# A table of PSUM banks, spread diagonal blocks and later row transposes in a macaron attention kernel

## The edit

Three things change in the attention stage. The bank of a job comes from a table that is worked out when the kernel is built: a job that ACT takes is counted as holding its bank for 5 jobs, one that DVE reads for 2, and each job gets the bank that is counted free first. The diagonal blocks, which stood inside or ahead of the blocks of their own tile, are spread at even distances over the early and the late list. The transposes of the maxima come three units behind the unit of the last piece that they need, where they came two behind; and units with few columns get fewer jobs, since the weight of a unit with c columns is 24 + c in place of 96 + c. The number of jobs, their instructions and their sizes stay the same.

```diff
 LAST_CHUNKS = 8
 
 
-def pieces(t):
-
-    w, a = divmod(t, BT)
-    full = [("full", t, h, c) for h in range(GH) for c in range(w)]
-    before = len(full) * 3 // 4
-    return full[:before] + [("diagonal", t)] + full[before:] + [("beside", t, j) for j in range(a)]
-
-
-EARLY = [p for t in range(EARLY_T) for p in pieces(t)]
-LATE = [p for t in range(EARLY_T, QT) for p in pieces(t)]
+def pieces(tiles, diagonals_from):
+
+
+    diagonals = [("diagonal", t) for t in tiles]
+    others = [p for t in tiles for w, a in [divmod(t, BT)] for p in
+              [("full", t, h, c) for h in range(GH) for c in range(w)] + [("beside", t, j) for j in range(a)]]
+    every = (len(others) - FOLD_LAG - 2 - diagonals_from) / len(diagonals)
+    out = list(others)
+    for k in reversed(range(len(diagonals))):
+        out.insert(diagonals_from + round(k * every), diagonals[k])
+    return out
+
+
+COPIES, FOLD_LAG = 4, 5
+EARLY = pieces(range(EARLY_T), 0)
+LATE = pieces(range(EARLY_T, QT), LAST_CHUNKS + 1)
 PIECE_PARTS = WINS - 1 + BT
 DIAGONAL_PART = PIECE_PARTS - 1
-COPIES, FOLD_LAG = 4, 5
+SCALAR_HOLD, VECTOR_HOLD = 5, 2
 
...
     kind, t = piece[:2]
     w, a = divmod(t, BT)
-    if piece in (EARLY[0], EARLY[10], EARLY[36], LATE[0]):
-        pe.wait_ge(m.quarter[s][w], visit * (16 * QDMAS))
+    for v in range(WINS):
+        if piece == next(p for p in EARLY + LATE if p[1] // BT >= v):
+            pe.wait_ge(m.quarter[s][v], visit * (16 * QDMAS))
...
 
 
     units = len(columns)
-    weight = [96 + c for c in columns]
+    weight = [24 + c for c in columns]
     placed, taken = [], 0
     for n in range(units):
         stop = len(stream) if n == units - 1 else round(len(stream) * sum(weight[:n + 1]) / sum(weight))
...
@@ -864,8 +871,8 @@
             jobs[n].insert(min(at, 2), (1, *job))
 
         SPLIT_LATE, SPLIT_EARLY = unit_of(("own", LATE[-1])), unit_of(("next", EARLY[-1]))
-        insert(SPLIT_LATE + 2, ("rows", False))
-        insert(SPLIT_EARLY + 2, ("rows", True))
+        insert(SPLIT_LATE + 3, ("rows", False))
+        insert(SPLIT_EARLY + 3, ("rows", True))
         for w in range(-1, WINS - 1):
             last = jobs[first_unit[w + 1] + (3 if w < 0 else 2)]
             last.append((max([j[0] for j in last], default=1), "window", w))
@@ -940,15 +947,34 @@
             n = taken_before(g, nxt, number)
             return n if g is None else g * TAKEN_A_GROUP + (TAKEN_BEFORE + n)
 
-        def previous_use(g, number):
-
-            if number >= RING:
-                return g, number - RING
+        def banks(jobs_in_order):
+
+
+            free, chosen = [0] * RING, []
+            for at, job in enumerate(jobs_in_order):
+                r = min(range(RING), key=lambda r: (max(free[r], at), free[r]))
+                free[r] = at + (SCALAR_HOLD if is_taken(job) else VECTOR_HOLD)
+                chosen.append(r)
+            return chosen
+
+        BANKS = {k: banks(kinds(*k) + [("window", WINS - 1)]) for k in ((None, True), (0, True), (0, False))}
+
+        def banks_of(g, nxt):
+            return BANKS[None if g is None else 0, nxt]
+
+        def bank_of(g, nxt, number):
+            return bank[banks_of(g, nxt)[number]]
+
+        def previous_use(g, nxt, number):
+
+            r = banks_of(g, nxt)[number]
+            own = [m for m in range(number) if banks_of(g, nxt)[m] == r]
+            if own:
+                return g, nxt, own[-1]
             if g is None:
                 return None
-            if isinstance(g, int) and g == 0:
-                return None, max(m for m in range(BEFORE) if m % RING == number)
-            return g - 1, max(m for m in range(PER_GROUP) if m % RING == number)
+            at, jobs_there = (None, BEFORE) if first(g) else (g - 1, PER_GROUP)
+            return at, True, max(m for m in range(jobs_there) if banks_of(at, True)[m] == r)
 
         def groups(eng, body):
 
...
@@ -1078,25 +1104,25 @@
                 if not (g is None or first(g)) or n >= COPIES:
                     act.wait_ge(folded, copies_done(g, nxt, number) - (COPIES - 1))
                 act.wait_ge(job_ready, jobs_done(g, number + 1))
-                nc.scalar.activation(copies[:, n % COPIES, :], bank[number % RING][:, :], ACT.Copy).then_inc(taken, 1)
-
-            def rows_out(g, number, early):
+                nc.scalar.activation(copies[:, n % COPIES, :], bank_of(g, nxt, number)[:, :], ACT.Copy).then_inc(taken, 1)
+
+            def rows_out(g, nxt, number, early):
...
@@ -1217,9 +1243,9 @@
                         if is_copied((what, arg)):
                             to_fold.append((number, s if what == "own" else 1 - s, arg))
                         elif what == "own":
-                            piece(g, s, number, arg)
+                            piece(g, nxt, s, number, arg)
                         elif what == "next":
-                            piece(g, 1 - s, number, arg)
+                            piece(g, nxt, 1 - s, number, arg)
                     for k in range(len(unit), 5):
                         split_between(n, k)
                 for number, at, p in to_fold:
@@ -1229,7 +1255,7 @@
                 split(0, 0, True, k, None, None, None)
             for number, job in enumerate(kinds(None, True)):
                 if not is_taken(job):
-                    piece(None, 0, number, job[1])
+                    piece(None, True, 0, number, job[1])
             for number, job in enumerate(kinds(None, True)):
                 if is_copied(job):
                     fold(None, True, 0, number, job[1])
@@ -1239,18 +1265,17 @@
         def _(pe):
             def free(g, number, nxt=True):
 
-                use = previous_use(g, number)
+                use = previous_use(g, nxt, number)
                 if use is not None:
-                    at, n = use
-                    full_list = nxt if at is g else True
-                    if is_taken(kinds(at, full_list)[n]):
-                        pe.wait_ge(taken, taken_done(at, full_list, n + 1))
+                    at, full, n = use
+                    if is_taken(kinds(at, full)[n]):
+                        pe.wait_ge(taken, taken_done(at, full, n + 1))
                     else:
-                        pe.wait_ge(job_read, reads_done(at, full_list, n + 1))
+                        pe.wait_ge(job_read, reads_done(at, full, n + 1))
 
             def piece(g, s, number, p, visit, nxt=True):
                 free(g, number, nxt)
-                piece_scores(pe, m, s, p, bank[number % RING], visit).then_inc(job_ready, 1)
+                piece_scores(pe, m, s, p, bank_of(g, nxt, number), visit).then_inc(job_ready, 1)
 
             def rows(g, number, early, split_count, nxt=True):
...
```

More of the change, by code:

```diff
@@ L1088, in rows_out @@
                     act.wait_ge(rows_stored, per_group(g, 32, 32 if early else 16))
-                nc.scalar.activation(max_rows[0:n, :, :], bank[number % RING][0:n, 0:PARTS * P // 2].bitcast(BF16)
+                nc.scalar.activation(max_rows[0:n, :, :], bank_of(g, nxt, number)[0:n, 0:PARTS * P // 2].bitcast(BF16)
                                      .rearrange("r (c x) -> r c x", c=PARTS), ACT.Copy).then_inc(rows_ready, 1)
@@ L1092, in rows_out, with turn_out @@
                 act.sem_inc(taken, 1)
-            def turn_out(at, g, number, w):
+            def turn_out(at, g, nxt, number, w):
                 act.wait_ge(job_ready, jobs_done(at, number + 1))
@@ L1098, in turn_out @@
                     act.wait_ge(normalised, per_group(g, WINS, w))
-                nc.scalar.activation(turned[:, :], bank[number % RING][:, :], ACT.Copy).then_inc(taken, 1)
+                nc.scalar.activation(turned[:, :], bank_of(at, nxt, number)[:, :], ACT.Copy).then_inc(taken, 1)
             def null_job(number):
@@ L1126, in jobs_at @@
                             if what == "rows":
-                                rows_out(g, number, arg)
+                                rows_out(g, nxt, number, arg)
                             elif what != "window":
@@ L1130, in jobs_at @@
                             elif arg >= 0:
-                                turn_out(g, g, number, arg)
+                                turn_out(g, g, nxt, number, arg)
                             elif first(g):
@@ L1134, in jobs_at @@
                             else:
-                                turn_out(g, g - 1, number, WINS - 1)
+                                turn_out(g, g - 1, nxt, number, WINS - 1)
                     act.wait_ge(pv_done, raised(g, NU, n - ERING + 1))
@@ L1153, in _ @@
                 if job[0] == "rows":
-                    rows_out(None, number, True)
+                    rows_out(None, True, number, True)
                 elif is_copied(job):
@@ L1157, in _, with piece @@
             groups(act, step)
-            turn_out(GROUPS - 1, GROUPS - 1, LAST, WINS - 1)
+            turn_out(GROUPS - 1, GROUPS - 1, False, LAST, WINS - 1)
         @block.vector
         def _(dve):
```

(8 more changed lines are left out.)

## The program it belongs to

```python
x = x + 0.5 * moe(layernorm(x))            # top-1 routing, 8 experts, capacity T // 8
x = x + attention(layernorm(x))            # causal, 16 heads of 16, 2 x 2048 tokens, D = 256
x = x + 0.5 * moe(layernorm(x))

sim = where(j > i, -max, (q * dh ** -0.5) @ k.T)
m = max(sim, axis=-1)                      # the true row maximum is subtracted
e = exp(sim - m)
out = (e @ v) / (sum(e, axis=-1) + 1e-8)   # then @ Wo.T
```

## The kernel as it stood

| | before |
|---|---|
| median of 3 runs | 1324.68 us (1321.01 to 1327.28) |
| profiled execution | 1323.97 us, span 1322.2 us |
| PE busy | 1074.0 us, 81% of the span |
| DVE busy | 892.7 us, 68% |
| ACT busy | 716.3 us, 54% |
| POOL busy | 542.2 us, 41% |
| mean granted clock of PE | 0.907 of full speed |

### One profiled run, no edit

How to read it: one execution, slowest core, us unless ns; L and a number is a source line. 1 busy time by engine, 2 the same in 40 slices (tenths; PEclk the granted TensorE clock), 3 DMA queues, 4 the chain that set the end, 5 groups by cost and what they waited for, 6 DMA issues and landing times. The chain is left out here.

```text
span 1322.2 us, 42802 instructions
## 1 busy us (share of the span) xinstructions
PE 1074.0 (81%) x16856; PEld 608.9 (46%) x16856; DVE 892.7 (68%) x1796; ACT 716.3 (54%) x925; POOL 542.2 (41%) x661
## 2 busy tenths in 40 slices
PE   3737056887899999999899999899999999789280
PEld 3736033443344445444444444444444443579270
DVE  4715064788788888888788888788988950166150
ACT  1201011221587788788688788687788789522010
POOL 1648525422242443443343343253253242215486
PEclk9869567999799999999899999999999999885595
DMA  9756444443250120120120120020030000152564
GB/s 317 236 184 71 62 162 142 161 152 128 79 170 17 44 76 3 46 75 4 34 83 8 32 84 8 19 89 18 17 88 18 6 3 2 41 187 73 177 69 56
DMA packets 88335, 107.04 MB, mean 81 GB/s; under 512 B 23624, under 2 KB 77601, under 8 KB 87848
## 3 DMA queue, kind: packets, MB, share of 16 engines
q1 hardware_dynamic: 74752, 87.17, 20.4%
q0 software_dynamic: 12288, 16.22, 7.3%
q10 hardware_dynamic: 1088, 0.79, 0.2%
HBM read 53.94 MB, written 50.86 MB: 79 GB/s over the span
## 5 line engine op out<-in xcount | busy, mean ns | idle before, releaser
L1140 ACT ACTIVATE at_e<-at_s 128x1024 f32<-128x1024 f32 (+3 forms) x640 | 545.7, 902 | 138.5 <-PE at_s L1331 136.7
L580 DVE TENSOR_REDUCE pm<-at_b 128x1 f32<-128x512 f32 x712 | 455.5, 685 | 82.3 <-PE at_b L562 79.8
L1331 PE MATMUL at_s<-q,k 99*32 99x512 bf16 (+3 forms) x5120 | 356.7, 351 | 11.7 <-issue 6.9
L1287 PE MATMUL at_o<-at_e,v 128*32 128x512 f32 (+3 forms) x2560 | 299.3, 532 | 2.1 <-DVE pm L580 1.5
L562 PE MATMUL at_b<-k,q 96*32 96x512 bf16 x2848 | 272.3, 388 | 12.3 <-ACT at_copies L1081 5.8
L1331 PEld LDWEIGHTS at_s<-q,k 99*32 99x32 bf16 x5120 | 132.8, 97 | 131.0 <-ACT at_e L1140 41.8
L1051 POOL TENSOR_SCALAR_AFFINE_SELECT at_e<-at_e 128x256 f32<-128x256 f32 x256 | 102.0, 407 | 186.2 <-ACT at_e L1140 183.1
L1025 POOL TENSOR_SCALAR_AFFINE_SELECT at_copies<-at_copies 128x512 f32<-128x512 f32 x116 | 73.6, 635 | 216.3 <-ACT at_copies L1081 213.7
L562 PEld LDWEIGHTS at_b<-k,q 96*32 96x32 bf16 x2848 | 79.9, 96 | 150.2 <-DVE pm L580 63.9
L568 PEld LDWEIGHTS at_b<-k,q 96*32 96x32 bf16 x4640 | 91.5, 97 | 91.0 <-issue 35.0
L582 DVE TENSOR_REDUCE pm<-at_b 128x4 f32<-128x512 f32 x174 | 115.7, 687 | 20.1 <-PE at_b L568 19.1
(11 more groups left out here) (125 smaller groups left out, 1133.0 us busy)
## 6 DMA issues: line engine op xcount, KB each, us to landing
slots<-empty SPq DMA_DIRECT2D x16, 516.0 KB, 8.8
f_xe<-slots SPq DMA_DIRECT2D x16, 516.0 KB, 7.1
q_parts<-pr_parts SPq DMA_DIRECT2D x8, 768.0 KB, 5.1
k_parts<-pr_parts SPq DMA_DIRECT2D x8, 768.0 KB, 4.0
q<-q_parts SPq DMA_DIRECT2D x32, 192.0 KB
k<-k_parts SPq DMA_DIRECT2D x32, 192.0 KB
X<-x SPq DMA_DIRECT2D x4, 1024.0 KB, 9.7
sum<-X SPq DMA_DIRECT2D x1, 4096.0 KB, 14.5
```

Source lines behind the costliest of these rows:

```text
L580: return nc.vector.tensor_reduce(rows[:, h, c:c + 1], values, AX.X, ALU.max)
L1140: nc.scalar.activation(ex[n % ERING][:, 2 * half:2 * half + 2, off:WIN], score[half][:, :, off:WIN], ACT.Exp).then_inc(exp_done, 1)
L1287: last = pe.matmul(sums[32 * h:32 * h + 32, off:WIN], V[s][:, kb * GH + h, :], ex[n % ERING][:, h, off:WIN], start=(kb == 0), stop=(kb == ...
L1331: last = pe.matmul(score[half][k:k + COLS, h, off:WIN], K[s][:, kb // BT, hh, key:key + COLS], Q[s][:, w, hh, off:WIN], start=True, stop=True)
```

## Timing with the edit

New time over old: 1.0223, so slower.

| | before | after |
|---|---|---|
| median | 1323.41 us (1321.01 to 1327.28, 4 runs) | 1353.01 us (1351.88 to 1355.55, 4 runs) |
| ratio | | 1.0223, 95% interval 1.0193 to 1.0254 |
| span of the profiled execution | 1322.2 us | 1350.1 us |
| busy PE, DVE, ACT | 1074.0, 892.7, 716.3 us | 1085.7, 892.2, 721.4 us |

The change is slower by 2.2%, about 30 us. DVE and ACT do the same work; the time is idle time in the attention stage. By the starts of the exponentials in the two traces, one of the six middle groups took 101.1 us on average before and 105.1 us after: some 4.0 us in each of the seven groups that do the full list of jobs make up the 28 us by which the spans differ.

What follows compares the result with a forecast made beforehand. The prediction took the coupling through PE's in-order issue to bound the attention stage, with no engine full. From 1324.7 us it took 15 us for bank waits and 1 us for later rows: about 1309 us, range 1286 to 1330 us.

Steps and rivals of the forecast that it cites:

- What bounds the stage: Attention stage: no engine is full; PE's in-order issue sets the time, ACT idling 19.4 us of 100 behind PE's scores.
- The waits that the change removes: Attention stage: PE's waits for banks ACT must empty, 3.9 us in 100, 31 us over the stage; 15 us counted saved.
- The other side: Attention stage: two banks in turn raise DVE's waits by 5 to 6 us in 100, giving 1336 us; slower chance 0.18.
- The rows a unit later: Transposes of the maxima: PE's wait for split maxima goes, 5 us at most, 1 to 2 us counted; rows arrive in time.
- The new order: Attention stage: evenly spread diagonals and lighter narrow units should smooth DVE's and ACT's load; no separate sum given.

## Review

### Why the prediction was wrong

**The main cause.** The table of banks made the kernel slower, because it took banks from DVE. The three banks had been used in turn, so within a group a bank always came back after three jobs. Sparing ACT's bank for five jobs leaves DVE's pieces two banks, or one where two jobs of ACT lie close: in a list of 142 jobs, 43 jobs get a bank that DVE had two jobs before, and 4 the bank that it had for the job just before. With the table alone the old kernel took 1341.3 us, against 1323.7 us before (ratio 1.0137, interval 1.0111 to 1.0163); with everything but the table (banks in turn again) the change took 1330.5 us in place of 1353.0 us. With 27 short returns in place of 47, by holds of 4 and 2 in the table alone, the cost fell from 17.6 to 9.4 us.

**What bounds the stage: right.** The prediction said that no engine is full and that the coupling sets the time, through PE's order. DVE and ACT have the same work after, and in the 100 us from 500 to 600 us they get 4.4 and 3.3 us less of it done.

**The waits that the change removes: right in kind and size, wrong in worth.** PE's weight loads for pieces waited 3.9 us for banks in ACT's hands in the 100 us from 600 to 700 us; after, none of these waits is left. The prediction counted half of it, over the stage 15 us, as saved. This is the step that failed. It let no more than the other half come back as waits for DVE's banks, and gave DVE's slack of about 12 us in 100 as a reason for not counting the whole. But the waits of pieces for DVE's banks rose by 10.7 us in these 100 us, from 12.2 to 22.9 us, almost three times what was taken away, and in place of 15 us saved the kernel took 30 us more. Such a wait makes DVE idle itself, whatever slack it has: with one bank left, DVE's reduces started every 1.20 us, at 0.69 us each, since PE could write the next piece only after the read, and DVE could read it only after the write. The Trainium skill, in "Perfetto Trace Analysis", section "Matmuls", says that independent matmul groups should go round different PSUM banks, so that ACT's or DVE's reading of one overlaps the matmuls of the next. By that rule fewer banks for the pieces mean less overlap, and the trace agrees with it by the gap of 0.51 us ahead of such a reduce.

**The other side.** The prediction had named this mechanism as the strongest way to be wrong, with a rise of 5 to 6 us in 100 and 1336 us. The mechanism is the one that came; its size was 10.7 us in the same 100 us. Its rate of time for waits does not hold, though: counted one for one over the 790 us of the stage, 10.7 - 3.9 = 6.8 us in 100 would be 54 us, and 30 us came, so a wait of the weight loads is not in each case a loss of time. The rise could have been counted ahead: the table is known when the kernel is built, and so is the number of jobs after which each bank comes back.

**The rows a unit later: size within the error.** The prediction counted 1 to 2 us for it, of "some 5 us at most"; its own figure, 0.60 us twice in each of 8 groups, makes 9.6 us. Alone, in the kernel before, the later rows gave a ratio of 0.9992 (0.9970 to 1.0014), so neither this gain nor none is excluded. The later rows did not hold up the next group, as said: the load of the maxima was issued 7 us ahead of its first scores, and PE's gap before these was 3.62 us where it had been 3.86 us.

**The new order, left out of the sum.** The prediction put no sum on the spread diagonals and the lighter narrow units. With the banks in turn, spread diagonals, new weights and later rows together cost 0.39% (0.18 to 0.61%). By the trace they speed up the first 20 units of a group, from 51.1 to 49.0 us, and lose it at unit 21 of the 40, which takes 5.00 us in place of 2.32: POOL waits there for the load of the next group's values, ahead of the masks that PE needs. With POOL's copy of the values four units later, this order took 1313.4 us, 0.68% under the kernel before. How much of it is the order and how much the later copy by itself isn't told apart, since the copy was not moved in the kernel before; there unit 21 took 2.1 to 3.2 us, so little was to be gained. With the whole change the slow table hid this stall: unit 21 took 2.75 us, and the group reached unit 20 only 52.2 us after its start, in place of 49.0.

Spread diagonals and new weights were not run apart, so their shares stay open. The costs don't simply add up: 18 us for the table in the old order and 5 us for the rest make 23 us, and the whole change cost 30. The stall at unit 21 does not explain the difference, it makes it wider: it is in the 5 us and, for the larger part, not in the 30 us. Beside the new order with the copy later, 9 us under the kernel before, the whole change is 39 us slower. So the table costs about twice as much in the new order as in the old, with as many short returns (47 in both), and why it does, beyond single places such as the unit where three pieces in a row got one bank, isn't settled.

### What to carry to other kernels

A change that hands out scarce buffers must be counted for all their users: before building, list for every job after how many jobs its buffer comes back, and who read it last. Taking a wait off one reader by sparing its buffer shortens the round of the others, and a round of two or one puts writer and reader in turn; if the spared wait is small (here 3.9 us in 100), try the buffers in turn first. Where an in-order helper engine waits for a load, put that wait where nothing urgent stands behind it, since a faster order ahead of it only arrives at the wait earlier.

### What the runs showed that was not expected

- One bank in the hands of PE and DVE in turn gave a piece every 1.20 us, where the reduce takes 0.69 us: the hand-over cost DVE 0.51 us of idle time per piece.
- A wait of PE that is taken away can come back in another place: before, PE waited 7.8 us in the 600 us from 450 to 1050 us for the split maxima, ahead of the row transposes. With the rows alone a unit later no such wait is in the trace, but PE's waits for DVE's banks ahead of the row and window transposes rose from 1.7 to 7.7 us, and the time of the kernel shows no difference (ratio 0.9992).
- In the six middle groups POOL copied the next group's values 50 to 54 us after the start of a group, before, after and with the banks in turn, and where it waited for their load this was about 16 us after the load was issued; so a faster first half of the group ran into it.
